# Filling the constant rows of the score operands on GpSimd instead of VectorE

### Which function is being tuned?

```python
x = x + _L0_attn_a_ref(_layernorm(x), gamma, beta, w_qkv)      # causal
x = x + _L0_ffn_ref(_layernorm(x), w_gate, w_up, w_down)
x = x + _L0_attn_b_ref(_layernorm(x), w_qkv, w_proj, b_proj)   # not causal
x = x + _L0_ffn_ref(_layernorm(x), w_gate, w_up, w_down)

# attention, 16 heads of 64, x is 2048 x 1024 on each core
sim = q @ k.T * 64 ** -0.5           # causal: masked above the diagonal
attn = softmax(sim)
out = attn @ v

# the feed-forward weights are quantised once
scale = 1.0 / clip(mean(abs(w)), 1e-05)
wq = clip(round(w * scale), -1.0, 1.0) / scale
```

### Which lines change?

`pad` moves from VectorE's program to GpSimd's. In the first attention VectorE wrote the four rows of buffer 0 before the last two projections of pair 0, and those of buffers 1 and 2 at every fourth of the first 32 score steps; GpSimd now writes all 12, one after each of the fetches 24 to 35. In the second attention it writes the 12 in a row, after the loads of the value weights and before those of pair 2.

```diff
-                def pad(g, step):
...
-                        dve.wait_ge(S["lxh"], 16 * (f + 1))
-                        dve.memset(KB[0:64, :], 0.0).then_inc(S["pads"], 1)
...
-                for step in range(4):
-                    pad(0, step)
                 take(0, 5, 6)
                 take(0, 7, 7)
...
-                    if t < 32 and t % 4 == 2:
-                        pad(1 + t // 16, t // 4 % 4)
...
+            def pad(f, g, step):
+
+                QA, QB, KA, KB = QK[g]
+                if step == 0:
+                    pool.wait_ge(S["lxh"], 16 * (f + 1))
+                    pool.memset(KB[0:64, :], 0.0).then_inc(S["pads"], 1)
+                elif step == 1:
+                    pool.memset(KA[64:65, :], 1.0).then_inc(S["pads"], 1)
+                elif step == 2:
+                    pool.memset(QB[0:64, :], 0.0).then_inc(S["pads"], 1)
+                else:
+                    pool.wait_ge(S["pads"], n.now("pads"))
+                    pool.memset(KB[0:1, :], 1.0).then_inc(S["pads"], 1)
+                n.up("pads")
...
                 if i in (56, 80):
                     weight_qk(True, 2 if i == 56 else 3)
                 fetch(i)
+                if 24 <= i < 36:
+                    pad(0, (i - 24) // 4, i % 4)
...
             pool.wait_ge(S["qf"], NBLK * NHT)
             weights_v(False)
+            for g in range(3):
+                for step in range(4):
+                    pad(1, g, step)
             for c in range(2, NPAIR):
                 weight_qk(False, c)
```

More of the change, by code:

```diff
@@ L1227, in attn @@
                 rep = NPAIR * f
-                def pad(g, step):
-                    QA, QB, KA, KB = QK[g]
-                    if step == 0:
-                        dve.wait_ge(S["lxh"], 16 * (f + 1))
-                        dve.memset(KB[0:64, :], 0.0).then_inc(S["pads"], 1)
[L1235 to L1242, removed]
                 def take(c, o, k):
```

### Where does the old version spend its time?

The page is one execution under the profiler, slowest core; times in us unless marked ns, Lnnn a source line. Parts: engine busy times, 40 slices in busy tenths (PEclk is TensorE's granted clock), DMA queues, the critical chain, the costliest instruction groups (busy, mean ns, idle before and its releaser), DMA issues.

```text
span 3334.4 us, 62149 instructions; the slowest of 8 cores (3293.0 to 3334.4 us)
## 1 busy us (share of the span) xinstructions
PE 2908.3 (87%) x18530; PEld 1396.1 (42%) x18848; DVE 2154.6 (65%) x3096; ACT 1750.0 (52%) x3134; POOL 339.7 (10%) x224
## 2 busy tenths in 40 slices
PE   3878888886799999998688989899887899999998
PEld 1334444444344444443323444444444344444443
DVE  3465677777578565652478888888973568565642
ACT  3678656655445343321315888878875345343421
POOL 0111377771000000000000000000000000000000
PEclk9978888877999999999798999999998999999999
DMA  7555477774545464647200000000212444464645
GB/s 210 158 186 166 127 208 205 202 223 146 207 162 167 161 200 149 212 144 212 91 7 8 8 8 8 8 2 2 58 59 89 156 154 165 160 207 142 205 147 189
DMA packets 127964, 443.38 MB, mean 133 GB/s; under 512 B 15264, under 2 KB 15520, under 8 KB 127264
## 3 DMA queue, kind: packets, MB, share of 16 engines
q1 hardware_dynamic: 109024, 366.50, 33.7%
q0 software_dynamic: 18624, 72.88, 8.2%
HBM read 395.16 MB, written 58.72 MB: 136 GB/s over the span
## 4 chain that ended last, share of the span: by engine, by line
PE 57%; DVE 13%; issue 11%; ACT 11%; DMA 6%; DVEq 1%; ACTq 0%; POOL 0%; SPq 0%; another core or an unknown queue 0%; POOLq 0%
PE PA L594 9%; PE PB L786 6%; PE PB L827 6%; PE PA L827 6%; PE PA L536 6%; PE PA L616 6%; PE PA L786 6%; PE PB L560 5%; ACT E L1019 4%; DVE mx L1271 3%; ACT sil L1066 3%; PE PB L529 2%; DVE tgb L1487 2%; DVE rm L1458 2%; PE PB L653 2%
## 5 line engine op out<-in xcount | busy, mean ns | idle before, releaser
L1019 ACT ACTIVATE E<-PA 128x512 bf16<-128x512 f32 (+3 forms) x1664 | 883.0, 576 | 351.1 <-PE PA L616 190.7
L1271 DVE TENSOR_REDUCE mx<-PB 128x2 f32<-128x1024 f32 (+3 forms) x787 | 894.6, 1158 | 260.3 <-PE PB L560 168.9
L616 PE MATMUL PA<-Vp,E 128*128 128x65 bf16 x6272 | 429.4, 202 | 51.9 <-DVE OQ L1294 23.2
L616 PEld LDWEIGHTS PA<-Vp,E 128*128 128x128 bf16 x6272 | 371.2, 104 | 241.8 <-issue 110.2
L786 PE MATMUL PB<-xT,WGU 128*128 128x512 bf16 x2006 | 448.9, 382 | 14.7 <-DVE HP L1498 5.8
L594 PE MATMUL PA<-QA,KA 65*128 65x512 bf16 (+1 forms) x832 | 332.4, 421 | 60.6 <-ACT E L1019 47.5
L560 PE MATMUL PB<-KA,QA 64*128 64x512 bf16 (+3 forms) x787 | 311.2, 395 | 35.7 <-DVE mx L1271 33.4
L594 PE MATMUL PA<-QB,KB 128*128 128x512 bf16 (+3 forms) x756 | 271.9, 379 | 61.1 <-ACT E L1019 53.5
L560 PE MATMUL PB<-KB,QB 64*128 64x512 bf16 (+3 forms) x787 | 312.5, 397 | 0.0
L1070 ACT ACTIVATE hab<-HP 128x512 f32<-128x512 f32 x256 | 161.3, 630 | 283.3 <-DVE HP L1498 283.3
L786 PEld LDWEIGHTS PB<-xT,WGU 128*128 128x128 bf16 x2048 | 200.5, 98 | 261.1 <-issue 29.9
(11 more groups left out here) (164 smaller groups left out, 3060.5 us busy)
## 6 DMA issues: line engine op xcount, KB each, us to landing
WGU<-wgu_t SPq DMA_DIRECT2D x254, 512.0 KB, 3.8
WD<-wd_t SPq DMA_DIRECT2D x128, 512.0 KB, 4.0
win<-wg POOLq DMA_DIRECT2D x35, 512.0 KB, 5.1
X<-x SPq DMA_DIRECT2D x8, 2048.0 KB, 12.2
win<-wu POOLq DMA_DIRECT2D x32, 512.0 KB, 4.7
win<-wd POOLq DMA_DIRECT2D x32, 512.0 KB, 4.9
wgu_t<-wtr SPq DMA_DIRECT2D x64, 256.0 KB, 3.4
win<-wu SPq DMA_DIRECT2D x32, 512.0 KB, 5.1
```

What stands on the lines that cost most here:

```text
L616: mm = pe.matmul(OV[:, j, 0:65], E[t % NE][:, j * 128:(j + 1) * 128], V4[:, kt, 2 * c + hl, 0:65], start=(kt == 0 and j == 0), stop=last, ...
L1019: act.activation(E[t % NE][:, c0:512], RB[bank_of["S", t]][:, c0:512], AF.Exp, scale=0.125).then_inc(S["exp"], 1)
L1271: dve.tensor_reduce(mx4[:, qt, :, ch], ps[:, :, 0:w], AXX, ALU.max).then_inc(S["aread"], 1)
```

### How fast was the old version?

| | |
|---|---|
| time, median of 3 runs | 3326.08 us (3317.93 to 3326.85) |
| profiled execution: its time, span of its slowest core | 3335.9 us, 3334.4 us |
| PE busy | 2908.3 us (87%) |
| DVE busy | 2154.6 us (65%) |
| ACT busy | 1750.0 us (52%) |
| POOL busy | 339.7 us (10%) |

### Faster or slower?

Run time stayed within half a per cent, down by 0.27%.

| | before | after |
|---|---|---|
| time, median of 13 runs of each | 3326.57 us | 3312.95 us |
| ratio after / before, 95% interval | | 0.9973 (0.9964 to 0.9982) |
| profiled execution: span of its slowest core | 3334.4 us (core 4) | 3310.0 us (core 2) |
| profiled execution: median span of the 8 cores | 3311.6 us | 3299.6 us |
| VectorE busy | 2154.6 us | 2114.5 us |

The kernel became 0.27% faster, some 9 us (0.0027 x 3326.6), 6 to 12 us by the interval.

What follows compares the result with a forecast made beforehand. Bounds: the weight-fetch chain through GpSimd and ScalarE from about 125 to 200 us in the first attention, and VectorE in each attention's first 32 score steps. Terms -14 - 4 + 6 = -12 us gave 3315 us, range 3301 to 3340 us.

Steps and rivals of the forecast that it cites:

- 12 us: Whole kernel: the forecast's net gain, summed as -14 - 4 + 6 = -12 us.
- within 0.3%: Whole kernel: outcome class with the time changed by no more than 0.3% either way; chance 0.28.
- faster by over 0.3%: Whole kernel: outcome class with a gain above 0.3%; chance 0.5.
- 14 us: Second attention, early score steps: eight memsets leave VectorE, 14.1 us in sum; 14 us gained, all on the path.
- My sum: Second attention, early score steps: eight memsets' 14.1 us, checked against the next stretch's 334 matmuls in 41 us.
- 4 us gained in the first attention: First attention, first 32 score steps: VectorE is the tight engine; removing its memsets gains 4 us.
- 6 us lost to GpSimd's memsets between the fetches: First attention, fetches 24 to 35: about 1.5 us per round of three fetches, 6 us over four rounds.
- the fetches are on the path: First attention, about 125 to 200 us: the chain runs through weight fetches, so added GpSimd time is all on the path.
- my strongest way to slower: First attention: GpSimd fills at its multiply's pace, 5.7 us per memset; fetches slip 30 to 45 us, about 3347 us.
- the memsets elsewhere cost nothing: Second attention: GpSimd's twelve memsets come before a load that has time; no cost in the sum.
- the four which VectorE wrote for pair 0 in each attention give nothing back: Pair 0, each attention: these four memsets lie where VectorE waits for TensorE anyway; removing them gives nothing.

### Why was the prediction right, and which of its steps were not?

The forecast was 3315 us (3301 to 3340) with faster as the likeliest outcome; the time was 3312.95 us, ratio 0.9973 (0.9964 to 0.9982). The total was right, by one sound step and, by luck, through two wrong ones that nearly cancelled (-4 and +6 us). The gain of 0.27% is smaller than the 0.36% that 12 us would have been: it lies in the class "within 0.3%", which had a chance of 0.28, and not in the likelier "faster by over 0.3%"; its interval, 0.18 to 0.36%, covers both.

**The main cause: eight memsets off VectorE in the second attention.** At the head of that attention's score loop VectorE finds the row maxima that TensorE waits for, and the memsets stood among them. With them gone from VectorE, the first 64 score steps take 51.2 us in place of 64.0 us. Moving only the second attention's memsets gave the same (51.4 us); moving only the first attention's left 64.0 us; with the later four of the eight back on VectorE it was 58.3 us. These are times of traces, medians of eight cores, and they reproduce to 0.3 us from kernel to kernel.

**That step was predicted as 14 us, from the pace of the next stretch; it measured 12.8 us.** The 14 us were the memsets' own time, 8 x 1.765 us; the pace that was to bear them out gives 14.9 us (213 matmuls at 334 in 41 us take 26.1 us, not 41). The size was right, the place not quite: nearly nothing fell in steps 0 to 16 (14.6 us before, 14.4 us after), where three of the eight memsets started, 9.3 us in steps 16 to 32, and 3.3 us in the next 32, where at most the last one ran. The delay by the earlier memsets came due behind them: with the later four alone on VectorE steps 16 to 32 took 17.1 us, with all eight 21.6 us, with none 12.3 us. By its share in TensorE's time about half of the gain is the clock; no run changed the clock by itself. On core 2 TensorE's idle time fell by 6.2 us and its busy time by 6.5 us for the same matmuls, with a granted clock of 0.86 and then 1.00 where 0.74 and then 0.84 stood before (1.0 is 2.4 GHz, 0.5 is 1.2 GHz). With four memsets back, TensorE was busy for 6.1 of 9 us and the clock in the following 9 us was 0.55. The Trainium skill ("TensorE: Matmul & The Clock Gate", Part 1) says that the throttled clock is the default and that activity releases it. The second attention agrees, with these 6.1 us and the 0.55 behind them; the first attention bears it out less well: before the change TensorE was busy there for 7.0 us or more of the first 8 us of the score loop and for 7.2 us of the next 8, on every core, and the clock stayed at 0.50 in these. My sum went by the pace of a stretch that itself still ran at 0.93, and so held this effect without naming it.

**Wrong: 4 us gained in the first attention. It was nothing.** Steps 0 to 32 took 36.3 us before and 36.6 us after. I had seen that VectorE was busy for 31.2 of 40 us and taken that for a limit; the same row has TensorE at 34.3 of 40 us and clock 0.61. TensorE starts those steps at clock 0.5, before the change for the first 22 to 27 us of them, busy for most of it; behind that come the projection weights of pair 2, which GpSimd issues only after fetch 56. With the memsets gone TensorE did get ahead: from 8 to 16 us into these steps it was busy for 7.9 of 8 us where it had been for 7.2, or ran part of them at the full clock (three cores). But on core 2 the first matmul with these weights starts at 220.1 us before and at 219.8 us after, and the wait for them grew from 0.8 to 1.9 us (0 to 0.8 us before and 0.3 to 3.0 us after on all eight cores): what TensorE had gained, it stood for. With this load issued earlier the memsets did show a price, 35.8 us on VectorE against 33.8 us on GpSimd for the 32 steps, but 0.7 us over 64. What holds the pace of steps 32 to 64 there wasn't isolated. ScalarE's magnitudes, one in every three steps, are the likely candidate, argued only.

**Wrong: 6 us lost to GpSimd's memsets between the fetches. It was 1.3 us there, and 0.5 us at the first score.** The first exponential came at 197.4 us against 196.9 us. I had the duration nearly right (2 us; 1.80 us measured) and then charged every round of three fetches 1.5 us. What counts is the pace: a fetch and a memset are 0.53 + 1.80 = 2.33 us, and the fetches before came every 2.33 us too (medians of eight cores; twelve intervals, 27.9 us before and 29.2 us after). The memsets fill GpSimd's waiting, all of it. That the fetches are on the path was right: with each memset written twice GpSimd needs 4.24 us per fetch, the first exponential came 20.3 us later, and the ratio to the kernel before turned to 1.0028 (1.0016 to 1.0040). A GpSimd that filled as slowly as it multiplies, my strongest way to slower, would by the same reckoning have lost still more; it doesn't: 1.80 us for 2048 elements against 2.86 us for the 1024 of a multiply. The Trainium skill ("GPSIMD Engine Reference", section "Engine selection") calls GpSimd's one-input elementwise operations roughly line-rate beside VectorE's. The multiply is such an operation and doesn't bear it out: 2.86 us for 1024 float32 elements to int16, where VectorE's `tensor_scalar` on as many float32 elements, to bf16, took 0.81 us.

**Right: the memsets elsewhere cost nothing.** Those of the second attention run on GpSimd at about 1641 to 1663 us on core 2, a good 80 us ahead of the first score near 1746 us. That the four which VectorE wrote for pair 0 in each attention give nothing back holds for the second, where the stretch with them moved by 1.4 us the wrong way. In the first a little may have come back: fetch 24, ahead of every memset on GpSimd, was issued at 134.9 us in place of 136.3 us (medians of eight cores; 134.8 to 135.7 us in the five kernels with these memsets on GpSimd, 135.4 to 136.7 us in the three with them on VectorE). This would explain why 1.3 us between the fetches became 0.5 us at the first score; it isn't shown.

The traces' 12.8 us and the timed 9 us (6 to 12 us by the interval) differ. The median span of the eight cores fell by 12.0 us in the two traces, but the time is that of the slowest core, and the spans differ by 41.4 us in the execution traced before and by 17.5 us in the one after. What the difference is made of stays open.

### What carries over to other kernels?

A busy share, even one of 78%, doesn't make an engine the limit: ask what ends TensorE's waits in that stretch, and what comes next when that is gone. Work that is put between the links of a latency chain is nearly free while it and the link together take no longer than the chain's own pace (2.33 us of 2.33 us cost 1.3 us over twelve links here), and costs in full above it (4.24 us per link cost 20 us); so compare paces, not sums. When waits of TensorE are taken away, look at the granted clock in the stretch behind as well, as half of the gain can lie there.

### What did the runs show of the hardware?

- A memset of 2048 bf16 elements takes 1.79 to 1.82 us on GpSimd, on 64 partitions or on one, and 1.765 us on VectorE. Memset behind memset, the starts lie 1.85 us apart on GpSimd and 2.27 us apart on VectorE, which shows 0.4 to 0.6 us of idle time ahead of each; so a memset took more of VectorE than its row says.
- GpSimd's memsets didn't slow VectorE beside them: on core 2 a row maximum over 1024 elements took 1.223 us before and 1.225 us after, from 136 to 166 us. The Trainium skill ("SBUF — State Buffer", section "Who interferes with whom") has `tensor_reduce` never contending with GpSimd on trn2; these two numbers agree.
- The granted clock of the first 8 us of a score loop was 0.50 to 0.54 in both attentions, on every core of all eight kernels, after 8 us in which TensorE was busy for 0.8 to 4.3 us. In the second attention it was 0.93 to 1.00 in the next 8 us. In the first attention it stayed at 0.50 in the next 8 us on every core of the three kernels with the memsets on VectorE, with TensorE busy for 7.2 us of them, and on 30 of the 40 cores of the five others, with 7.9 us; on the other ten it was 0.71 to 0.85. That it stays low there was not expected, and no run here explains it.
